# GNN forward pass: two edge streams with window widths of 10 and 18 destinations instead of 20 and 20

## What was changed

The window width becomes WINS = (10, 18): 10 destinations for groups of the first half, 18 for those of the second. OHQ, the three matmuls and the write-back take 25 x 10 = 250 or 25 x 18 = 450 columns instead of 500. The number of passes is computed from the larger of the greatest span of all groups and 1.8 times the greatest span of the first half, divided by 18. The stride QS of the codes goes from 22 to 20.

```diff
-WIN = 20
+WINS = (10, 18)
+WIN = max(WINS)
 QS = WIN + 2
...
+        iota_win = [iota_code[:, NT * WINS[1]:], iota_code[:, 0:NT * WINS[1]]]
...
+            for h in range(2):
+                nc.gpsimd.iota(iota_win[h], pattern=[[QS, NT], [1, WINS[h]]], base=0, channel_multiplier=0,
+                               allow_small_or_imprecise_dtypes=True).then_inc(s_const, 1)
...
-                            last = nc.tensor.matmul(psum[:, 4 + k % 4, 0:NT * WIN], lhsT=OHR[:, k // (HB // 2) % 2, :, k % 2, k % (HB // 2) // 2 * 2 + j],
-                                                    rhs=OHQ[:, (2 * k + j) % RING, :], start=(j == 0), stop=False)
+                            last = nc.tensor.matmul(psum[:, 4 + k % 4, 0:NT * WINS[k % 2]], lhsT=OHR[:, k // (HB // 2) % 2, :, k % 2, k % (HB // 2) // 2 * 2 + j],
+                                                    rhs=OHQ[:, (2 * k + j) % RING, 0:NT * WINS[k % 2]], start=(j == 0), stop=False)
...
-                        nc.tensor.matmul(psum[:, 4 + k % 4, 0:NT * WIN], lhsT=identh2[:, :],
-                                         rhs=adj3[:, :, bass.ds(b, WIN)], start=False, stop=True).then_inc(s_built, 1)
+                        nc.tensor.matmul(psum[:, 4 + k % 4, 0:NT * WINS[k % 2]], lhsT=identh2[:, :],
+                                         rhs=adj3[:, :, bass.ds(b, WINS[k % 2])], start=False, stop=True).then_inc(s_built, 1)
...
-                        nc.scalar.activation(adj3[:, :, bass.ds(b, WIN)], psum[:, 4 + k % 4, 0:NT * WIN].rearrange("p (q c) -> p q c", c=WIN),
+                        nc.scalar.activation(adj3[:, :, bass.ds(b, WINS[k % 2])], psum[:, 4 + k % 4, 0:NT * WINS[k % 2]].rearrange("p (q c) -> p q c", c=WINS[k % 2]),
                                              ACT.Copy, scale=0.5).then_inc(s_land, 1)
...
+            V.did(vec.tensor_reduce(small[0:1, 38:39], psum[0:1, 4, 0:RP // 2], AX.X, ALU.max))
...
+            V.do(vec.tensor_scalar(small[0:1, 38:39], small[0:1, 38:39], WINS[1] / WINS[0], None, ALU.mult))
+            V.do(vec.tensor_tensor(small[0:1, 32:33], small[0:1, 32:33], small[0:1, 38:39], ALU.max))
...
-                vec.tensor_scalar(code_c, rel_a, -1.0, float(WIN), ALU.max, ALU.min).then_inc(s_code, 1)
+                for h in range(2):
+                    vec.tensor_scalar(code_c[:, h * NH:(h + 1) * NH], rel_a[:, h * NH:(h + 1) * NH], -1.0, float(WINS[h]), ALU.max, ALU.min).then_inc(s_code, 1)
...
-                vec.tensor_scalar(rel_a, rel_a, float(WIN), None, ALU.subtract).then_inc(s_code, 1)
+                for h in range(2):
+                    vec.tensor_scalar(rel_a[:, h * NH:(h + 1) * NH], rel_a[:, h * NH:(h + 1) * NH], float(WINS[h]), None, ALU.subtract).then_inc(s_code, 1)
...
-                            last = vec.tensor_scalar(OHQ[:, (2 * k + t) % RING, :], iota_code[:, :], code_c[:, bass.ds(i * UNR + (k % 2 * NH + k // 2 * 2 + t), 1)], None, ALU.is_equal)
+                            last = vec.tensor_scalar(OHQ[:, (2 * k + t) % RING, 0:NT * WINS[k % 2]], iota_win[k % 2], code_c[:, bass.ds(i * UNR + (k % 2 * NH + k // 2 * 2 + t), 1)], None, ALU.is_equal)
...
-                vec.tensor_scalar(base_row[0:1, :], base_row[0:1, :], float(WIN), float(LASTBASE), ALU.add, ALU.min).then_inc(s_code, 1)
+                for h in range(2):
+                    vec.tensor_scalar(pair[:, :, h], pair[:, :, h], float(WINS[h]), float(LASTBASE), ALU.add, ALU.min).then_inc(s_code, 1)
```

More of the change, by code:

```diff
@@ L132, in gnn @@
         idx_src = sb("idx_src", [P, NC], U32)
-        iota_code = sb("iota_code", [P, NT * WIN], F16)
+        iota_code = sb("iota_code", [P, NT * sum(WINS)], F16)
         iota_256 = sb("iota_256", [P, 256], F16)
@@ L331, in gnn @@
         PAIRS = ((0, 2, 4, 6), (0, 2, 6))
-        NCONST = 8
+        NCONST = 9
         XP = [scr[:, k * 1800:(k + 1) * 1800].bitcast(BF16).rearrange("p (q j f) -> p q j f", j=3, f=D) for k in range(2)]
@@ L459, in _ @@
                                     pattern=[[-1, P]], channel_multiplier=1).then_inc(s_const, 1)
-            nc.gpsimd.iota(iota_code[:, :], pattern=[[QS, NT], [1, WIN]], base=0, channel_multiplier=0,
-                           allow_small_or_imprecise_dtypes=True).then_inc(s_const, 1)
+            for h in range(2):
+                nc.gpsimd.iota(iota_win[h], pattern=[[QS, NT], [1, WINS[h]]], base=0, channel_multiplier=0,
+                               allow_small_or_imprecise_dtypes=True).then_inc(s_const, 1)
             nc.gpsimd.iota(iota_256[:, :], pattern=[[1, 256]], base=0, channel_multiplier=0,
@@ L1002, in _ @@
             with dve.Fori(0, most // WIN + 1) as p:
-                c0 = dve.snap(p * 4)
+                c0 = dve.snap(p * 7)
                 dve.wait_ge(s_code, c0 + 1)
-                vec.tensor_scalar(code_c, rel_a, -1.0, float(WIN), ALU.max, ALU.min).then_inc(s_code, 1)
-                dve.wait_ge(s_code, c0 + 2)
+                for h in range(2):
+                    vec.tensor_scalar(code_c[:, h * NH:(h + 1) * NH], rel_a[:, h * NH:(h + 1) * NH], -1.0, float(WINS[h]), ALU.max, ALU.min).then_inc(s_code, 1)
+                dve.wait_ge(s_code, c0 + 3)
                 vec.tensor_tensor(code_c, code_c, q_c, ALU.add).then_inc(s_code, 1)
-                vec.tensor_scalar(rel_a, rel_a, float(WIN), None, ALU.subtract).then_inc(s_code, 1)
-                dve.wait_ge(s_code, c0 + 4)
+                for h in range(2):
+                    vec.tensor_scalar(rel_a[:, h * NH:(h + 1) * NH], rel_a[:, h * NH:(h + 1) * NH], float(WINS[h]), None, ALU.subtract).then_inc(s_code, 1)
+                dve.wait_ge(s_code, c0 + 6)
                 dve.sem_inc(s_mark, 1)
@@ L1019, in _ @@
                         for t in range(2):
-                            last = vec.tensor_scalar(OHQ[:, (2 * k + t) % RING, :], iota_code[:, :], code_c[:, bass.ds(i * UNR + (k % 2 * NH + k // 2 * 2 + t), 1)], None, ALU.is_equal)
+                            last = vec.tensor_scalar(OHQ[:, (2 * k + t) % RING, 0:NT * WINS[k % 2]], iota_win[k % 2], code_c[:, bass.ds(i * UNR + (k % 2 * NH + k // 2 * 2 + t), 1)], None, ALU.is_equal)
                         last.then_inc(s_oh, 1)
                 dve.wait_ge(s_land, p * NH + (NH + 2))
-                vec.tensor_scalar(base_row[0:1, :], base_row[0:1, :], float(WIN), float(LASTBASE), ALU.add, ALU.min).then_inc(s_code, 1)
-                dve.wait_ge(s_code, c0 + 5)
+                for h in range(2):
+                    vec.tensor_scalar(pair[:, :, h], pair[:, :, h], float(WINS[h]), float(LASTBASE), ALU.add, ALU.min).then_inc(s_code, 1)
+                dve.wait_ge(s_code, c0 + 8)
             dve.sem_inc(s_adj, 1)
```

## The computation

```python
# N = 3125 nodes, D = 48 features, E = 100000 edges, sorted by dst
dst = minimum((3125 * uniform(key3, (100000,)) ** 2.0).astype(int32), 99999)
order = argsort(dst, stable=True); src = src[order]; dst = dst[order]
edge_index = stack([src, dst])
h = maximum(_layernorm(x), 0.0);  x = x + _L0_gnn_ref(src, dst, h)      # 2 propagations, normalised adjacency
h = maximum(_layernorm(x), 0.0);  x = x + _L1_gnn_ref(h, edge_weight1, ...)  # a message per edge, gathered by (src, type)
h = maximum(_layernorm(x), 0.0);  x = x + _L2_gnn_ref(h, edge_index, ...)    # 10 propagations
h = maximum(_layernorm(x), 0.0);  x = x + _L3_gnn_ref(h, edge_index, ...)    # an MLP per edge, then the segment mean
```

## The kernel as it stood

| | |
|---|---|
| median of the runs | 3071.67 us (3067.65 to 3073.21) |
| profiled execution, its own time | 3072.77 us |
| its span in the profile | 3070.9 us |
| one-hot matmuls of the build (PE L544) | x784, 237.1 us busy |
| OHQ one-hots (DVE L1020) | x784, 225.2 us busy |
| write-back (ACT L803) | x392, 236.6 us busy |
| gathers of layer 1 (POOL L493) | x784, 752.7 us busy |
| gathers of layer 3 (POOL L505) | x784, 744.6 us busy |

### Its profile

The page is one execution under the profiler, slowest core; times in us unless marked ns, Lnnn a source line. Parts: engine busy times, 40 slices in busy tenths (PEclk is TensorE's granted clock), DMA queues, the critical chain, the costliest instruction groups (busy, mean ns, idle before and its releaser), DMA issues.

```text
span 3070.9 us, 64330 instructions
## 1 busy us (share of the span) xinstructions
PE 1987.0 (65%) x18482; PEld 1383.7 (45%) x18533; DVE 1863.3 (61%) x6281; ACT 798.0 (26%) x1562; POOL 1530.8 (50%) x1619
## 2 busy tenths in 40 slices
PE   3999988754111111111129999979888888888887
PEld 2444687554111111111129999964444444444443
DVE  7999864465555545555566666675555555555555
ACT  2788810231000000000000000024444444444443
POOL 4000000377777777777730000027777777777774
PEclk9999988755555555555559999969999999999998
DMA  1000000111111111111100000013332223333322
GB/s 29 1 0 0 1 2 19 58 20 21 20 20 20 20 19 20 20 20 20 20 10 3 2 3 3 3 29 53 53 53 52 52 52 54 52 53 53 52 52 38
DMA packets 201967, 81.83 MB, mean 27 GB/s; under 512 B 147816, under 2 KB 201432, under 8 KB 201824
## 3 DMA queue, kind: packets, MB, share of 16 engines
q0 software_dynamic: 50176, 38.64, 8.3%
q1 hardware_dynamic: 151648, 41.21, 6.5%
HBM read 73.17 MB, written 6.53 MB: 26 GB/s over the span
## 4 chain that ended last, share of the span: by engine, by line
PE 35%; POOL 30%; issue 23%; DVE 5%; DMA 4%; ACT 2%; POOLq 1%; DVEq 0%; SPq 0%; ACTq 0%
POOL scr L493 17%; POOL adj L505 13%; PE psum L597 13%; PE psum L544 6%; PE psum L551 3%; PE psum L592 2%; DMA scr<-msg_table,scr 2%; DMA adj<-node_table,adj 2%; PE psum L721 1%; PE psum L731 1%; PE psum L715 1%; ACT adj L812 1%; PE psum L737 1%; PE psum L634 1%; PE psum L724 1%
## 5 line engine op out<-in xcount | busy, mean ns | idle before, releaser
L493 POOL DMA_INDIRECT scr<-msg_table,scr x784 | 752.7, 960 | 766.6 <-issue 758.1
L505 POOL DMA_INDIRECT adj<-node_table,adj x784 | 744.6, 950 | 725.8 <-issue 702.8
L645 PE MATMUL psum<-scr 128*128 128x48 bf16 x2352 | 129.0, 215 | 787.0 <-DVEq L1153 787.0
L645 PEld LDWEIGHTS psum<-scr 128*128 128x128 bf16 x2352 | 103.5, 116 | 815.1 <-DVEq L1153 815.1
L597 PE MATMUL psum<-scr,adj 128*128 128x144 bf16 x6600 | 414.5, 226 | 0.0
L597 PEld LDWEIGHTS psum<-scr,adj 128*128 128x128 f16 x6600 | 412.9, 98 | 0.0
L838 ACT COPY scr<-idx_msg 128x4 uint32 (+1 forms) x196 | 37.7, 193 | 907.1 <-PE psum L645 905.1
L803 ACT ACTIVATE adj<-psum 128x500 f32 x392 | 236.6, 608 | 71.8 <-PE psum L551 43.3
L544 PE MATMUL psum<-scr 128*128 128x500 f16 x784 | 237.1, 384 | 23.9 <-DVE scr L1020 10.0
L1319 DVE CAST adj<-psum 128x192 bf16<-128x192 f32 x196 | 70.1, 358 | 300.1 <-PE psum L737 300.1
L1020 DVE TENSOR_SCALAR scr<-iota_code,scr 128x500 f16<-128x500 f16 x784 | 225.2, 347 | 6.0 <-PE psum L544 1.2
(11 more groups left out here) (223 smaller groups left out, 2945.9 us busy)
## 6 DMA issues: line engine op xcount, KB each, us to landing
adj<-rel_rows SPq DMA_DIRECT2D x196, 128.0 KB
scr<-msg_table,scr POOLq DMA_INDIRECT x784, 2.4
adj<-node_table,adj POOLq DMA_INDIRECT x784
adj<-in_edge_attr_dram SPq DMA_DIRECT2D x390, 16.0 KB
msg_table<-scr SPq DMA_DIRECT2D x25, 192.0 KB, 1.8
node_table<-adj SPq DMA_DIRECT2D x1, 600.0 KB, 5.1
x<-in_x_dram SPq DMA_DIRECT2D x1, 576.0 KB
out_dram<-x SPq DMA_DIRECT2D x2, 288.0 KB
```

The costliest lines, as they stand in the source:

```text
L493: pool.indirect_dma_start(out=GM[:, k, t * D:(t + 1) * D], out_offset=None, in_=msg_table, in_offset=bass.IndirectOffsetOnAxis(ap=IDX[:, k ...
L505: pool.indirect_dma_start(out=G3[:, k, t, 0:D], out_offset=None, in_=node_table, in_offset=bass.IndirectOffsetOnAxis(ap=IDX3[:, k, t:t + 1 ...
L645: last = nc.tensor.matmul(psum[:, 4 + k % 2, 0:D], lhsT=OH1[:, k % 2, t, :], rhs=GP[:, k % 2, t, j, :], start=(t == 0 and j == 0), stop=(t ...
```

## Measured

Faster: a run takes 1.3% less time than it did.

The changed kernel takes 3035.98 us (median of 5 runs, 3029.82 to 3038.42) against 3073.21 us of the kernel before in the same series (3067.65 to 3076.79): a ratio of 0.9874, 95% interval 0.986 to 0.9888, so 1.3% faster. In microseconds that is 37 by the medians and 39 by the ratio. The forecast gain was 28 us (3044 us, range 3036 to 3058). The way was right, the gain too small by a quarter, and 3035.98 lies just under the range. The profiled span is 3034.1 us against 3070.9.

The account below looks back on a forecast made before the run. The prediction took VectorE to bound the build: 3071.67 us, less 29.4 for narrower one-hots, plus about 1 for work ahead of the build, gives about 3044 us, 8 times in 10 between 3036 and 3058.

Parts of the forecast that it names:

- VectorE bounds the build: Build: VectorE, busy 48.30 of 50 us, sets the pace; four steps fall from 3.02 to 2.72 us.
- A column costs VectorE 0.25 ns: OHQ one-hots in the build: 150 fewer columns on average save 37.5 ns each, 29.4 us over 784.
- TensorE's and ScalarE's gain becomes idle time: Build: matmuls and write-back shrink too, but VectorE keeps the end of the chain, so their saving adds nothing.
- TensorE held by its issue would leave half the gain: Build: a smaller miss, in which issue holds TensorE and half the gain remains; no chance of its own given.
- About 1 us for the split updates: Ahead of the build: split updates of codes and three small steps cost about 1 us in all, an estimate.
- One pass or a second pass: Build: too wide a group span reruns all 392 steps, about 267 us more, some 3311 us; left out of the range.
- Everything behind moves forward unchanged: Stages after the build: they start earlier, with their length unchanged.

## Looking back

### Why the gain was larger than predicted

The main cause of the measured time: **TensorE's instruction stream, and not VectorE, set the pace of the build. The change took 30% of the columns out of that stream, and the build became 40.2 us shorter (294.8 to 254.6 us from the first to the last one-hot of destinations). VectorE's own saving, on which the forecast rested, was worth nothing by itself.** Narrowing VectorE's one-hots alone left the kernel where it was (ratio 0.9997, 0.9988 to 1.0007; 294.5 us for the same stretch). Narrowing the matmuls and the write-back alone, with VectorE at its old 500 columns, took 32.7 us out of the stretch (262.1 us; ratio 0.9903), down to what VectorE needs for 500 columns. Only from there on did VectorE's narrowing count: the other 7.5 us of the 40.2.

Point by point:

- **"VectorE bounds the build" was wrong; this is the step that failed.** It was read from the busy shares (VectorE 48.30 of 50 us, TensorE 47.59) and from a timeline in which VectorE's pieces seemed to have no gap (there was one of 0.06 us, ahead of the one-hots of the rows at 253.29 us). But VectorE's slices, the times from start to end that the profile gives, overlap: a one-hot of 500 columns has a duration of 347 ns, and unhindered ones start 259 ns apart. When one is held back and starts 380 ns after the one before it, the profile shows 30 ns of idle time instead of 120. Per period of four steps VectorE had 2.68 us of work and took 3.01. TensorE took 3.01 us too: eleven distances of 0.21 to 0.27 us between the starts of its matmuls, and one of 0.53 us across a register load of 332 ns in its sequencer. Taking those loads away, with no column changed, shortened the stretch from 294.8 to 264.6 us. The chain of waits pointed that way from the start: 95% TensorE and no VectorE from 100 to 350 us. The Trainium skill, "Perfetto Trace Analysis", section "Identifying the Most-Contended Engine", takes occupancy as the measure for VectorE and ScalarE, MFU (the arithmetic done as a share of the peak) and the busy share of the weight loads as the measure for TensorE, and the engine that comes out highest as the one to optimize. This trace does not agree: VectorE at 48.30 of 50 us had 11% of slack, and TensorE, whose weight loads were busy 24.24 of 50 us, set the pace.
- **"A column costs VectorE 0.25 ns" was right.** The one-hots take 284 ns at 250 columns and 334 at 450, and unhindered they start 196 and 247 ns apart where 500 columns had 259. Times 784 this is 29 us of VectorE's work. That it comes near the gain is luck: the true worth of VectorE's columns was 0 us alone and 7.5 us behind the narrower matmuls.
- **"TensorE's and ScalarE's gain becomes idle time" was wrong in the same way.** For TensorE it was the gain. Its matmuls start 0.21 us apart at 500 columns, and 0.105 and 0.19 at 250 and 450, all at a granted clock of 1.00. For 1176 matmuls that is about 74 us of columns (0.21 less the mean of 0.147), of which 40 arrived. Where the other 34 stayed: VectorE's floor after the change is 2.37 x 98 = 232 us, so no more than 63 could arrive. The register loads hold back another 16 us (the changed kernel without them: 238.9 us), and the last 7 us, from there to the floor, fit the waits of the third matmul for the write-back. ScalarE's own share is small: narrowing the write-back alone gave 4.4 us.
- **A risk that was named, "TensorE held by its issue would leave half the gain", had the right engine and the wrong sign.** TensorE was held in part by its sequencer, by the loads, before and after. But since TensorE set the pace before as well, the gain came out larger, 40.2 us of the build; taking the loads out of the changed kernel brought 15.7 us more.
- **"About 1 us for the split updates" was right:** the first one-hot starts 1.3 us later.
- **"One pass or a second pass" was put rightly:** 784 one-hots, one pass.
- **"Everything behind moves forward unchanged" was off by 6 us and then by 4 the other way.** The table stage of layer 1 takes 64 us instead of 58 with the same work, at a mean granted clock of 0.82 instead of 0.90; layers 2 and 3 gave some of it back. In other versions of the kernel that stage took 55 us at 0.96 and 58 at 0.90, also where the build was shorter than after this change (238.9 us); what sets the clock there is open. Without this loss the forecast would have missed by more.

The size: four steps were to take 2.72 us and took 2.60 on average; the build's term was put at 29.4 us and measured 40.2, the work ahead 1 and 1.3, and the later stages 0 and +2 us, which sums to the 37 us measured.

### What to carry to other kernels

Engines coupled by a ring run at the same pace, and so all look busy; where two are within a few per cent, busy shares don't tell which one sets it. Compare the distance of two starts in the loop with the least distance that the same instruction reaches anywhere: what is above it is waiting, even where no idle time is shown. The chain of waits is a hint and no proof: it is 99% TensorE as well in the kernel before without the register loads, where VectorE is within 1% of its floor, and still 57% TensorE and 22% VectorE where only the matmuls and the write-back are narrow and VectorE is busy 50.00 of 50 us. What settles it is to lighten one engine at a time. Count what the sequencer does between the matmuls as well: a register load every fourth step cost this loop 30 us, where 30% fewer columns on all three engines brought 40.

### What the runs showed of the hardware

- A load of four registers from SBUF takes 332 ns in TensorE's sequencer, and the distance of two matmul starts across it is 0.53 us on average, where the least of a 500-column matmul is 0.21. Between steps of three 500-column matmuls this isn't hidden: without the loads the time from the first to the last one-hot is 30.2 us shorter (264.6 instead of 294.8), about 0.33 us for each of the 91. ScalarE has the same number of loads of 308 ns; no run took those away.
- VectorE's slice is longer than the time that it holds the engine: 347 ns against 259 at 500 columns, and 284 against 196 at 250. With only the matmuls and the write-back narrowed the 500-column slice even grew to 370 ns in the median with the distance still 259; without the register loads, at the same distance, it stayed at 345. So the sum of durations is not a sum of work. The Trainium skill, "Perfetto Trace Analysis", "Per-instruction lifecycle", says that the profiled window of a VectorE instruction runs from the start in the ALUs to the acknowledge of the write. The overlap here agrees with that: the next instruction starts 88 ns before the end of the one before it.
